# Row sums of an adjacency panel: a matrix product with a column of ones in place of four transposes and a VectorE sum

### What does this kernel compute?

```python
def _L0_gnn_ref(h, adj, I, lambda_):
    lambda_max = 1.0 + jax.nn.relu(lambda_)
    alpha = (2.0 * lambda_max - 2.0) / lambda_max
    beta = 2.0 / lambda_max
    Ak = alpha * I + beta * adj
    row_sum = Ak.sum(axis=1)
    d_inv_sqrt = jnp.power(row_sum, -0.5)
    d_inv_sqrt = jnp.where(jnp.isinf(d_inv_sqrt), 0.0, d_inv_sqrt)
    A = d_inv_sqrt[:, None] * Ak * d_inv_sqrt[None, :]
    return A @ h
x = _layernorm(x + _L0_gnn_ref(x, adj, eye, L0_gnn_lambda_), axis=-1)
```

### What does the change do?

The row sums leave TensorE summed. Before, four transposes of the 128 x 128 slices of `part` filled a bank of PSUM, VectorE reduced it to `row_all` (128 x 4) and computed `rs` from that. For the last panels, which have no blocks summed on VectorE (`held_sums` is 0), the slices have one row and VectorE copied every 128th column. After, each slice is multiplied by a column of ones, the four results lie in four columns of the bank, and `rs` is computed from them in PSUM. The estimate of the chain in the model is altered with it, and the instruction that frees the bank is now the one that computes `rs`.

```diff
             elif kind == "scale":
-                gather_to(self.row_user[r].g + 1)
-                dve += 0.7
+                gather_to(self.row_user[r].g)
+                dve = max(dve, finished[self.row_user[r]])
+                taken[seen[0]] = dve + 0.2
+                seen[0] += 1
                 self.estimate[r] = dve
+                dve += 0.3
                 scaled_at[r] = dve + 1.3
...
-        row_all = sb("row_all", [P, K])
+        ones = sb("ones", [P, 1])
...
                 for k in range(K):
-                    mm = pe.transpose(row_bank(r)[:, k * P:k * P + n], part[:n, k:W:K], ident[:n, :n])
+                    mm = pe.matmul(row_bank(r)[:, k:k + 1], part[:n, k:W:K], ones[:n, :], start=True, stop=True)
                 mm.then_inc(row_summed, 1)
...
                 dve.wait_ge(row_summed, r + 1)
-                if held_sums[r]:
-                    nc.vector.tensor_reduce(row_all[:, :], by_k(row_bank(r)), AXIS.X, ALU.add).then_inc(gathered, 1)
+                below = row_bank(r)[:, :K]
+                if flat_of[r]:
+                    ins = nc.vector.scalar_tensor_tensor(rs[:, 0, :], below, beta, base[:, :], ALU.mult, ALU.add)
                 else:
-                    nc.vector.tensor_copy(row_all[:, :], row_bank(r)[:, 0:W:P]).then_inc(gathered, 1)
+                    ins = nc.vector.tensor_scalar(rs[:, 0, :], below, beta, alpha, ALU.mult, ALU.add)
+                ins.then_inc(gathered, 1)
                 dve.wait_ge(gathered, gather_count[0])
-                if flat_of[r]:
-                    link(nc.vector.scalar_tensor_tensor(rs[:, 0, :], row_all[:, :], beta, base[:, :],
-                                                        ALU.mult, ALU.add))
-                else:
-                    link(nc.vector.tensor_scalar(rs[:, 0, :], row_all[:, :], beta, alpha, ALU.mult, ALU.add))
...
+            nc.gpsimd.memset(ones[:, :], 1.0)
```

### Where does the old version spend its time?

How to read it: one execution, slowest core, us unless ns; L and a number is a source line. 1 busy time by engine, 2 the same in 40 slices (tenths; PEclk the granted TensorE clock), 3 DMA queues, 4 the chain that set the end, 5 groups by cost and what they waited for, 6 DMA issues and landing times.

```text
span 935.0 us, 8776 instructions
## 1 busy us (share of the span) xinstructions
PE 819.5 (88%) x2756; PEld 506.8 (54%) x2756; DVE 633.4 (68%) x930; ACT 501.6 (54%) x618; POOL 109.9 (12%) x119
## 2 busy tenths in 40 slices
PE   0077797798798898999999999999999999999995
PEld 0033242243354464555656657576867777777774
DVE  0421521521644566574979899997979999999997
ACT  6353043033063280626363737378888777689872
POOL 2000000000000000000000000001010131335533
PEclk9999999999999999999999999999999999999998
DMA  8999999999999999999999999999999999998961
GB/s 361 421 421 421 422 420 422 420 420 421 422 418 421 422 420 421 420 421 421 422 420 420 408 422 411 423 381 422 418 421 420 421 418 418 405 396 306 373 243 45
DMA packets 56492, 372.82 MB, mean 399 GB/s; under 512 B 6400, under 2 KB 6400, under 8 KB 12544
## 3 DMA queue, kind: packets, MB, share of 16 engines
q1 hardware_dynamic: 56448, 372.27, 97.0%
HBM read 368.05 MB, written 4.19 MB: 398 GB/s over the span
## 4 chain that ended last, share of the span: by engine, by line
PE 49%; DMA 29%; DVE 15%; issue 3%; ACT 2%; SPq 1%; POOL 1%; POOLq 0%; DVEq 0%; ACTq 0%
DMA slot<-adj_dram 25%; PE prod L658 14%; DVE slot_r L757 9%; PE resident L658 8%; PE prod L671 6%; PE prod L673 6%; PE prod L675 6%; DMA slot<-flat_dram 4%; PE resident L671 3%; PE resident L673 3%; PE resident L675 3%; DVE acc L765 1%; DVE slot L839 1%; SPq L614 1%; DVE part L845 1%
## 5 line engine op out<-in xcount | busy, mean ns | idle before, releaser
L974 ACT ACTIVATE hi<-slot 128x1024 fp32r<-128x1024 f32 x218 | 221.9, 1050 | 165.2 <-DMA slot<-adj_dram 128.1
L757 DVE TENSOR_TENSOR slot_r<-slot,hi 128x1024 fp32r<-128x1024 f32 x218 | 260.1, 1226 | 59.0 <-ACT hi L974 58.4
L658 PE MATMUL prod<-slot,y 128*128 128x512 f32 x568 | 257.9, 600 | 28.3 <-DMA slot<-adj_dram 24.7
L983 ACT ACTIVATE slot<-slot 128x2048 f32<-128x2048 f32 (+3 forms) x122 | 172.2, 1413 | 154.1 <-DMA slot<-flat_dram 154.0
L658 PEld LDWEIGHTS prod<-slot,y 128*128 128x128 f32 x568 | 106.9, 191 | 158.0 <-issue 151.0
L765 DVE TENSOR_TENSOR acc<-acc,prod 128x512 f32<-128x512 f32 x151 | 101.5, 680 | 98.1 <-PE prod L658 94.2
L658 PE MATMUL resident<-slot,y 128*128 128x512 f32 x320 | 145.8, 596 | 21.0 <-DMA slot<-adj_dram 21.0
L673 PE MATMUL prod<-slot_r,y_hi 128*128 128x512 f32 x340 | 135.0, 397 | 0.0
L671 PE MATMUL prod<-hi,y_hi 128*128 128x512 f32 x288 | 124.9, 434 | 1.6 <-DVE slot_r L757 0.9
L675 PE MATMUL prod<-hi,y_lo 128*128 128x512 f32 x288 | 112.8, 392 | 0.0
L658 PEld LDWEIGHTS resident<-slot,y 128*128 128x128 f32 x320 | 58.7, 190 | 92.7 <-issue 91.2
(11 more groups left out here) (94 smaller groups left out, 756.5 us busy)
## 6 DMA issues: line engine op xcount, KB each, us to landing
slot<-adj_dram SPq DMA_DIRECT2D x256, 1024.0 KB, 15.1
slot<-flat_dram SPq DMA_DIRECT2D x87, 1024.0 KB, 13.7
y<-x_dram SPq DMA_DIRECT2D x16, 256.0 KB, 7.4
slot<-x_dram SPq DMA_DIRECT2D x16, 256.0 KB, 11.0
out_dram<-slot SPq DMA_DIRECT2D x16, 256.0 KB, 9.1
lam_sb<-lam_dram SPq DMA_DIRECT2D x1, 0.5 KB, 2.8
```

What stands on the lines that cost most here:

```text
L658: mm = pe.matmul(bank(x), y[:, p, k * D:(k + 1) * D], slots[b.slot][:, k * W:(k + 1) * W], start=(begins and done == 1), stop=(last and do ...
L757: nc.vector.tensor_tensor(slots_r[b.slot][:, cols], slots[b.slot][:, cols], hi_part(n, F32), ALU.subtract).then_inc(lo_ready, 1)
L974: nc.scalar.activation(hi_part(n), slots[b.slot][:, h * HALF:(h + 1) * HALF], ACT.Copy).then_inc(hi_ready, 1)
L983: ins = nc.scalar.activation(part_of, part_of, ACT.Copy, accum_out=flat_sum[:, b.r % 2, k, j:j + 1])
```

### What were the times without the change?

| | |
|---|---|
| median of three runs | 936.52 us (936.5 to 937.04) |
| the profiled execution | 936.84 us, span 935.0 us |
| PE busy | 819.5 us, 88% |
| DVE busy | 633.4 us, 68% |
| ACT busy | 501.6 us, 54% |
| POOL busy | 109.9 us, 12% |
| DMA moved | 372.82 MB, mean 399 GB/s |

### What did the forecast say?

The prediction took full DMA queues to bound the kernel until about 800 us, then TensorE and VectorE working off the last products. Taking off VectorE's 1.2 us gave 936.5 - 1.2 = 935.3 us, range 931.5 to 939.0.

### Faster or slower?

Slower: a run takes 1.6% more time than it did.

The changed kernel takes 951.22 us (median of four runs, 949.7 to 952.8) against 936.67 us for the kernel before: ratio 1.0155, 95% interval 1.0142 to 1.0168. It is 14.5 us slower, outside the range of 931.5 to 939.0. The profiled execution has a span of 947.9 us, against 935.0 before.

A forecast was written before the change was run, and what follows sets the result against it.

The forecast's parts named there:

- TensorE gains next to nothing: Row sums on TensorE: four one-column transposes take the same 0.63 us as four with 128 columns, so no gain was counted.
- the DMA full until about 800 us: Whole kernel until about 800 us: DMA queues full at 421 to 419 GB/s, so early savings are mostly lost.
- VectorE's gain: Row scale on VectorE: 8.3 us removed, of which 0.8 us of late copies plus a share of last reductions gives 1.2 us.
- The altered model: Choice of split halves: chain about 1 us a panel shorter may move halves between engines, sign unknown, range widened both sides.
- the rival for a slower time: Late panels: three more splits of about 1.2 us on VectorE would give 939.3 us; chance of any slower result 0.22.

### Why was the prediction wrong?

The failed step is the one on TensorE: "TensorE gains next to nothing", the new products being said to move one column "behind the same weight loads". They don't have the same loads. Four transposes held TensorE for 0.39 us at panel 8; the products with ones held it for 1.65 us. Over the fifteen panels behind the first they held it 18.9 us longer than the transposes. With the transposes put back and all else of the change kept (the sum over the partial rows is then left out in eleven panels), the kernel took 935.0 us against 951.2: the products cost 16.2 us, and that is the cause of the measured result. The rows that the step was read from were of transposes, and a transpose's row is no price for a product.

The two factors in it can be told apart. A float32 product runs as two matmuls, each with its own weight load, and a transpose as one: eight passes, each a matmul with its load, for four products. This could be read in the page of the kernel before:

```profile
L974 ACT ACTIVATE hi<-slot 128x1024 fp32r<-128x1024 f32 x218 | 221.9, 1050 | 165.2 <-DMA slot<-adj_dram 128.1
L658 PE MATMUL prod<-slot,y 128*128 128x512 f32 x568 | 257.9, 600 | 28.3 <-DMA slot<-adj_dram 24.7
...
L658 PE MATMUL resident<-slot,y 128*128 128x512 f32 x320 | 145.8, 596 | 21.0 <-DMA slot<-adj_dram 21.0
...
L974 ACT ACTIVATE slot_r<-slot 128x1024 fp32r<-128x1024 f32 x72 | 71.8, 1046 | 4.9 <-PE prod L675 4.6
```

The 256 blocks have 512 halves, of which ScalarE splits 218 + 72 = 290. The other 222 are multiplied in float32, two products each, 444 in all, while line 658 counts 568 + 320 = 888 matmuls. And a product's load from every fourth column takes 325 ns. When the columns of the blocks were laid out so that each slice is contiguous, with the same eight passes in the same place, a load took 204 ns, the row sum 0.81 us, and the kernel 938.2 us. So the distance between the columns is worth about 13 us. The other 3 us are put down to the doubled passes; no run changed their number alone.

The Trainium skill, Advanced Engine Details and Errata, section SBUF Cachelines, says that SBUF has lines of 16 bytes and that touching a new one at each access is slower. Four float32 are 16 bytes, so each column of a slice lies in a line of its own, and the trace agrees: 325 ns against 204 for the loads of the products, and, for the transposes that turn the result at the end of the kernel, 204 against 140 in the run with contiguous slices. So a transpose's load pays for the distance too. The 204 ns of the row sums' transposes, whose slices are spaced in the same way, are not the price of neighbouring columns. On TensorE it is small there: four transposes hold it for 0.39 us with spaced columns and 0.35 with neighbouring ones, where the eight passes of a row sum's products go from 1.65 to 0.81. Only these two distances were run, and why a transpose's load is the shorter of the two at either distance, no run shows.

On what bounds the kernel, the prediction had the DMA full until about 800 us and took early microseconds as mostly lost to it. That held up to panel 3, whose row sum starts within 0.03 us of before. But TensorE had little room long before 800 us: panel 4, at 317 us, already starts 1.0 us late, and panel 11 was 7 us late. A saving and a cost are not alike here. Of the 8.3 us of work that VectorE was spared, 1.8 came through in the kernel's time; of the 18.9 us added to TensorE, busy for 93 to 100% between 300 and 800 us, 16.2 did.

VectorE's gain was 1.2 us in the prediction. With the transposes put back and the reductions and copies still gone it measured 1.8 us (ratio 0.9981, 0.9972 to 0.9991), so the size was close. It came late, as forecast: in that kernel's trace the row sums start within 0.3 us of before up to panel 13, at 708 us, and 0.7 us earlier at panel 15, at 764 us. How it divides between the copies and the last reductions, no run shows. The altered model, which was to widen the range on both sides and gave the rival for a slower time through more split halves, did nothing that can be measured: alone in the kernel before it took 937.2 us (ratio 1.0004, 0.9995 to 1.0013), and the change with the old model took 951.2 us.

Not all is settled. Nearly the same TensorE time spent outside the row sums, 18.6 us of passes over spaced columns put ahead of other products, cost 11.6 us and not 16.2. The other 4.6 us (the runs of the change alone spread from 949.7 to 952.8 us, and the profiled executions give 1.6) go with the place in the chain of the row scale, where VectorE waits 17.5 us for row sums in the changed kernel and 5.3 with the passes elsewhere. Whether that wait is their cause wasn't isolated.

### What carries over to other kernels?

Trading a transpose for a product is no even trade on TensorE: count the matmuls and weight loads that the trace shows for one float32 product in the same kernel, and price a product with one column by its loads: here a pass fell from 0.206 to 0.101 us when its load fell from 325 to 204 ns. Look at the distance between the columns of the stationary operand, and lay out the data so that they are neighbours, before a small product is put on a full engine. A busy share near 100% doesn't tell how much such an engine can still take; the start times of the same instruction in both traces, panel by panel, do.

### What did the runs show of the hardware that was not expected?

- A float32 product's weight load of 128 x 128 takes 325 ns with its columns 16 bytes apart and 204 ns with neighbouring columns; a row sum of eight such passes takes 1.65 and 0.81 us. A transpose's load of the same shape takes 204 ns with spaced columns and 140 with neighbouring ones, and four transposes take 0.39 and 0.35 us.
- With the columns spaced, a pass over one row is no cheaper than one over 128: panel 11, with one row, takes (660.48 - 658.53) / 8 = 0.244 us a pass, panel 8, with 128 rows, 0.206.
- 9.1 us of short passes put ahead of products, and ahead of their waits, cost 3.7 us; 18.6 us put behind these waits cost 11.6. Between 300 and 800 us TensorE's idle time took in 2.1 and 4.9 us of them, though its busy share in the kernel before read 93 to 100% there.
